# The causal mask of the softmax's diagonal steps: from GpSimd on the exponentials to TensorE in the score banks

### What does this kernel compute?

```python
xn = _layernorm(x)
q, k, v = split(xn @ c_attn_w.T)                 # 16 heads of 64, taken to 32 latents, rope on q and k
att = einsum('bhql,bhkl->bhqk', q_for_k, k_lat) * L ** (-0.5)
causal = jnp.tril(jnp.ones((T, T), dtype=bool))
att = jnp.where(causal[None, None], att, -jnp.inf)
att = jax.nn.softmax(att, axis=-1)
y = einsum('bhqk,bhkl->bhql', att, v_lat) @ l2o_w.T
s = y @ cproj_w.T
g = silu(ffn(xn))                                # gate, up, down, 3072 hidden
return x + s * g
```

### What was edited?

The two GpSimd instructions of each diagonal step, their semaphore and TensorE's wait for it are taken out. After the matmuls that add the negated row maximum, four more matmuls, one a head, add `mneg` transposed (weights `mneg`, moving data the identity, given twice) to the two blocks of 128 keys by 128 queries that the diagonal crosses. On these steps the semaphore that ScalarE's exponentials wait for is raised after the second and the fourth of the new matmuls.

```diff
@@ gpsimd_prog
-                if e[0] == "X":
-                    n = e[1]
-                    g, j, p = X_STEPS[n]
-                    if p == j:
-                        for hp in range(2):
-                            w = pT[n % 2][:, hp * 1024:(hp + 1) * 1024].rearrange(
-                                "p (h b q) -> p h b q", h=2, b=2)[:, :, :, 0:128]
-                            po.wait_ge(x_ev, 2 * n + hp + 1)
-                            po.affine_select(out=w, in_=w, pattern=[[0, 2], [0, 2], [1, 128]],
-                                             compare_op=ALU.is_ge, fill=0.0, base=0,
-                                             channel_multiplier=-1).then_inc(mask_p, 1)
@@ tensor_prog, scores
                     else:
-                        mm(bk[h][:, 0:256], sl, negm[h4, ns], False, True)
-                        ins = mm(bk[h][:, 256:384], sl, negm[h4, nd], False, True)
-                    if h % 2 == 1:
+                        mm(bk[h][:, 0:256], sl, negm[h4, ns], False, False)
+                        ins = mm(bk[h][:, 256:384], sl, negm[h4, nd], False, False)
+                    if p < j and h % 2 == 1:
                         ins.then_inc(x_mm, 1)
+                if p == j:
+
+                    for h in range(4):
+                        ins = mm(bk[h].rearrange("p (a q) -> p a q", a=2)[:, :, 0:128], cst("mneg"),
+                                 cst("ident").unsqueeze(1).broadcast_to([128, 2, 128]), False, True)
+                        if h % 2 == 1:
+                            ins.then_inc(x_mm, 1)
@@ tensor_prog, av
                 pe.wait_ge(x_ev, 2 * n + 2)
-                if p == j:
-                    pe.wait_ge(mask_p, 2 * diag_count[n])
```

More of the change, by code:

```diff
@@ L438, in build_nc @@
         x_ev = sem("x_ev")
-        mask_p = sem("mask_p")
         av_mm = sem("av_mm")
@@ L447, in build_nc @@
         add_v = sem("add_v")
-        diag_count = []
-        for (g, j, p) in X_STEPS:
-            diag_count.append((diag_count[-1] if diag_count else 0) + (1 if p == j else 0))
         def normalised(eng, tt):
```

### What does the profiler show before the change?

How to read it: one execution, slowest core, us unless ns; L and a number is a source line. 1 busy time by engine, 2 the same in 40 slices (tenths; PEclk the granted TensorE clock), 3 DMA queues, 4 the chain that set the end, 5 groups by cost and what they waited for, 6 DMA issues and landing times.

```text
span 1016.9 us, 22168 instructions; the slowest of 8 cores (1005.6 to 1016.9 us)
## 1 busy us (share of the span) xinstructions
PE 930.3 (91%) x8364; PEld 397.8 (39%) x8364; DVE 632.3 (62%) x888; ACT 464.7 (46%) x621; POOL 96.6 (9%) x173
## 2 busy tenths in 40 slices
PE   1767999999999999999999989999999999999885
PEld 1333444444444444433334334444444434444331
DVE  4435356588998999989999944225422631263568
ACT  1344333322222222222222257776767778667660
POOL 1000110000000000000000011012110212011010
PEclk9888999999999999999999979999999995999889
DMA  8942554001212222221222210110110114107425
GB/s 219 233 113 40 69 79 63 1 2 21 40 25 33 31 30 35 31 33 26 38 27 37 28 16 4 31 33 1 33 34 1 33 26 74 19 20 232 146 95 176
DMA packets 36375, 56.59 MB, mean 56 GB/s; under 512 B 3248, under 2 KB 19632, under 8 KB 36272
## 3 DMA queue, kind: packets, MB, share of 16 engines
q0 software_dynamic: 15120, 27.62, 18.9%
q1 hardware_dynamic: 21152, 27.55, 8.8%
HBM read 74.39 MB, written 8.39 MB: 81 GB/s over the span
## 4 chain that ended last, share of the span: by engine, by line
PE 79%; ACT 6%; DVE 6%; issue 5%; POOL 1%; DMA 1%; DVEq 0%; ACTq 0%; SPq 0%; POOLq 0%
PE PS L561 78%; ACT pT L1103 4%; POOL pT L554 1%; DVE hbuf L969 1%; DMA hbuf<-x 1%; DVE Dc L936 1%; PE PS L621 1%; DVE hbuf L820 1%; DVE Lc L924 1%; DVE hbuf L821 1%; DVE mp L900 0%; ACT hbuf L1064 0%; ACT L1130 0%; ACT L1056 0%; ACT pT L1130 0%
## 5 line engine op out<-in xcount | busy, mean ns | idle before, releaser
L561 PE MATMUL PS<-xnT,ring 128*128 128x512 bf16 x1536 | 366.6, 387 | 19.5 <-ACT pT L1130 17.4
L900 DVE TENSOR_REDUCE mp<-PS 128x2 f32<-128x1024 f32 (+3 forms) x320 | 326.0, 1061 | 46.1 <-PE PS L561 43.7
L1103 ACT ACTIVATE pT<-PS 128x1024 bf16<-128x1024 f32 (+1 forms) x288 | 264.4, 973 | 84.2 <-PE PS L561 83.2
L561 PEld LDWEIGHTS PS<-xnT,ring 128*128 128x128 bf16 x1536 | 142.3, 99 | 196.4 <-issue 56.2
L561 PE MATMUL PS<-hbuf,ring 128*128 128x512 bf16 x768 | 189.7, 387 | 0.4 <-DVE Dc L936 0.3
L1130 ACT ACTIVATE pT<-PS 128x512 bf16<-128x512 f32 x96 | 57.4, 598 | 150.2 <-PE PS L561 150.1
L1133 ACT ACTIVATE pT<-PS 128x512 bf16<-128x512 f32 x96 | 57.4, 598 | 140.0 <-PE PS L561 140.0
L561 PE MATMUL PS<-qT,kT 32*128 32x256 bf16 (+2 forms) x1280 | 93.7, 294 | 13.4 <-DVE hbuf L969 8.2
L561 PEld LDWEIGHTS PS<-hbuf,ring 128*128 128x128 bf16 x768 | 66.8, 99 | 89.8 <-issue 28.3
L916 DVE COPY Lc<-PS 128x256 f32<-128x256 f32 x32 | 13.6, 424 | 110.6 <-PE PS L561 110.5
L936 DVE COPY Dc<-PS 128x512 f32<-128x512 f32 x32 | 22.1, 692 | 92.4 <-PE PS L561 92.0
(11 more groups left out here) (73 smaller groups left out, 588.2 us busy)
## 6 DMA issues: line engine op xcount, KB each, us to landing
hbuf<-xT SPq DMA_DIRECT2D x32, 256.0 KB, 4.6
out<-hbuf SPq DMA_DIRECT2D x32, 256.0 KB, 2.3
ring<-wg POOLq DMA_DIRECT2D x24, 256.0 KB, 3.9
ring<-wu POOLq DMA_DIRECT2D x24, 256.0 KB, 4.5
hbuf<-wqkv POOLq DMA_DIRECT2D x24, 256.0 KB, 4.6
ring<-wd POOLq DMA_DIRECT2D x24, 256.0 KB, 5.1
hbuf<-x SPq DMA_DIRECT2D x8, 512.0 KB, 11.5
vS<-x SPq DMA_DIRECT2D x8, 512.0 KB, 17.4
```

Source lines behind the costliest of these rows:

```text
L561: return pe.matmul(out, lhsT, rhs, start=start, stop=stop, skip_group_check=True)
L900: ve.tensor_reduce(mp_buf(t, g)[:, 2 * hp:2 * hp + 2, c], pr[:, :, 0:N], AX.X, ALU.max).then_inc(m_v, 1)
L1103: sc.activation(pT[n % 2][:, hp * 1024:(hp + 1) * 1024].rearrange("p (h q) -> p h q", h=2)[:, :, 0:N], PS[:, b * 512:(b + 2) * 512].rearrange(
```

### How long did it take before?

| | |
|---|---|
| median of 3 runs | 1016.11 us (1015.31 to 1152.88) |
| the profiled execution's own time | 1018.4 us |
| its span, slowest core (core 7) | 1016.9 us |
| spans of the 8 cores | 1005.6 to 1016.9 us |
| mean granted TensorE clock of the cores | 0.961 to 0.978 |
| TensorE busy | 930.3 us (91%) |
| ScalarE busy | 464.7 us (46%) |
| VectorE busy | 632.3 us (62%) |
| GpSimd busy | 96.6 us (9%) |
| GpSimd's masking (L554) | 64 instructions, 40.7 us, 637 ns each |

### What was expected?

TensorE was taken to bound the softmax stage; 15 us of mask matmuls less 5.2 us of waits for GpSimd gave about +9.5 us, predicted as 1025 us, 8 times in 10 between 1019 and 1032.

### What happened to the run time?

Slower: a run takes 0.67% more time than it did.

The changed kernel took 1023.59 us (median of 12 runs, 1019.73 at the lowest) against 1016.38 us of the kernel before in the same runs: ratio 1.0067, 95% interval 1.0051 to 1.0084, so 7 us slower, which is under 1% but clear of the noise.

What follows compares the result with a forecast made beforehand.

Steps and rivals of the forecast that it cites:

- The price of the masks: Softmax stage, diagonal steps: four 256-column mask matmuls cost TensorE 0.44 us a step, 14.0 us for 32, say 15 us.
- an allowance for the clock: Softmax stage: in stretches at a lower granted clock the masks cost somewhat more than 14.0 us, say 15 us.
- The switch of weights: At the mask matmuls on TensorE: the switch hides, as in the row-maximum stage, so width alone counts.
- The waits that go: Softmax stage: TensorE's 5.2 us of waits for GpSimd's masking, in 13 of the diagonal steps, go.
- The 1% that the chain of waits gave it: Strongest way to end not slower: GpSimd's masking holds 1% of the span, some 10 us; if that goes, about 1018 us.
- Hardly any new wait for ScalarE: Diagonal steps: exponentials start up to 0.44 us later, but a 637 ns masking is gone, so hardly any new TensorE wait.
- The sum: Whole kernel: 15 us of masks less 5.2 us of waits, about +9.5 us, 1025.5 us.

### Why was the prediction right?

The main cause of the slowdown is TensorE's own time. The four mask matmuls of a diagonal step stand in TensorE's stream, which bounds the softmax stage, and cost 0.475 us a step: with no masking at all, 15 diagonal steps at full clock took 192.66 us, with the change's masks 199.79 us. For 32 steps that is 15.2 us. What the change removes from GpSimd was worth less, some 3 us in that stretch, since it only counted where TensorE waited for it.

- **The price of the masks** was forecast as 0.44 us a step from the column time of other matmuls, 15 us in all with an allowance for the clock. Measured: 0.475 us a step, 15.2 us. Columns carry most of it: with masks of 128 instead of 256 columns the same stretch took 196.79 us, so 128 columns of one matmul cost 50 ns. The switch of weights was taken to hide in full, and probably it doesn't: four masks took 0.54 us of TensorE's timeline, 0.1 us more than the columns forecast. Some 0.06 us a step of that fell into time in which TensorE would have waited (its time outside matmuls in the stretch fell from 6.96 us without any masking to 6.04). So the fit of 15 and 15.2 us is partly luck: at full clock 14.0 us were forecast, and the 1 us added for a lower clock happens to cover what columns left out. The page "TensorE: Matmul & The Clock Gate" of the Trainium skill (section "Back-to-back issue gap") gives the columns over 2.4 GHz plus 2.5 ns as the spacing of isolated matmuls at full clock, an estimate of 109 ns for 256 columns. The trace agrees, though its matmuls stand in a stream: 100 ns (twice the 50 ns) from the halved masks, and 109 ns from longer groups of matmuls in the kernel before, at a granted clock of 1.00.
- **The waits that go** were read as 5.2 us, from the view of waits up to 970 us; over the whole execution they are 6.0 us. The kernel without any masking gained 3.07 us in the same 15 steps (195.73 to 192.66), which held 3.1 us of these waits, and scaled to 32 steps that makes 6.5 us. For the whole time it measured 1012.16 us, ratio 0.9956 (0.9940 to 0.9971), some 4.5 us. So here the view of waits gave about the price of GpSimd's work. The 1% that the chain of waits gave it (some 10 us) overstated it; the likely reason, not tested, is that the chain counts the work itself along the path and not what its absence would save.
- **Hardly any new wait for ScalarE**, it was said, although the exponentials start later. So it was: 4.9 us of such waits in the stretch before, 4.7 us after.
- **The sum** was 15 - 5.2, which is 9.8 and was given as about +9.5 us; the likeliest time was 1025 us. At full clock it holds: the stretch grew by 4.26 us on the mean of the cores (195.55 to 199.81), and 4.26 x 32 / 15 = 9.1 us. The measured change, 7.2 us, is 2 us less. The record points to the granted clock as the missing term, by a correlation and not by a test; the prediction took it as a cost (the masks at the lower level) and not as something that might move. Over ten executions each, the mean granted clock of the cores was 0.969 before (in a later batch of executions) and 0.973 after. In those of before, cores at 0.963 took 1014.2 us on average and cores at 0.974 to 0.975 took 1008.0 us, so 0.004 is worth about 2 us. Cores at the same clock, 0.974 to 0.975, took 1008.0 us before and 1016.6 after: 8.6 us apart, near the sum. In the two profiled executions the shortfall lies at the start of the softmax stage. On the mean of the cores the stage began 1.4 us sooner after (its first score matmul at 587.6 us before, 586.2 after), which the change has no part in; and from there to the 2nd copy of the denominators took 12.0 us before and 10.9 after, though two masked steps lie there. From 590 to 595 us the granted clock of the cores was 0.50 to 0.75 before and 0.74 to 1.00 after.
- **My own later expectation that failed** was that of the masks added on top of GpSimd's masking: 1031 us expected, 1024.34 us measured (ratio 1.0087, 1.0060 to 1.0114). The two costs overlap: with the masks in the stream GpSimd's masking starts only 0.33 us later in a step and TensorE's next sums 0.54 us later, and TensorE's waits for GpSimd fell from 3.1 to 1.8 us in the stretch. So the stretch grew by 5.19 us and not by 7.1, which makes 11.1 us for 32 steps. The whole grew by 8 us; the mean clock in that kernel was 0.975, which may be the rest. Its 1.8 us of waits were worth 1.13 us (its stretch of 200.92 us against 199.79 with the masks alone).

Open is whether the masks themselves raise the clock. The kernels with all the mask matmuls have the higher means (0.973 and 0.975; 0.970 without any masking, 0.972 with half the columns, from two executions), but the first steps of the softmax stage were quicker than before without any masking too (10.5 us against 12.0, mean of the cores), and nothing here varied the clock alone.

### What carries over to other kernels?

Work that moved from an idle engine to the one that bounds the stage cost nearly its full length there (7.13 of 8.05 us), and saved only about the waits that the bounding engine had for the idle one (3.07 us): price both per step before moving such work, the first by columns and what the timeline shows around them, the second by the view of waits, which can overstate (1.8 us of waits were worth 1.13 in the kernel masked twice). To compare variants that differ by less than a per cent, cut the traces at the same instruction in a stretch where every kernel has the full clock; here that resolved a few tenths of a microsecond, where whole runs scatter by several.

### What was not expected of the hardware?

The recorded length of a matmul says little about what it costs in a stream. Each mask is recorded with 273 ns (the median from 600 to 960 us of after), yet the 60 masks of 15 diagonal steps lengthened that stretch by only 119 ns each (7.13 us / 60), since matmuls overlap. The page "Trainium Kernel Development and Optimization" of the Trainium skill (section "Performance Expectations") warns that matmul busy time is a bad metric for how close a kernel is to roofline, because matmuls are pipelined. The overlap is seen here, but the busy time of a stretch at full clock was a fair guide: it rose by 8.05 us (185.70 without any masking, 193.75 after) where the stretch grew by 7.13. Over the whole execution it rose by only 5.7 us (930.3 to 936.0), but those two ran at mean clocks of 0.961 and 0.971 and can't be compared.

The first softmax steps run at the lower of the two clock levels, 1.2 GHz, for a while. Before them TensorE had waited 3.1 us for VectorE's last row maximum. From 590 to 595 us the granted clock of core 7 was 0.50 in the kernel before. The windows view of core 7 from 590 to 600 us, the kernel before first and then after, has the clock third from the end: 0.66 and 0.93. Some of this is only when the stage began in that execution (its first score matmul at 588.75 us before, 587.00 us after), but the steps themselves were slower too: from that matmul to the 2nd copy of the denominators 12.06 us before (588.75 to 600.81) and 10.91 after (587.00 to 597.91).

```profile
588.75 0.51 PE L561 MATMUL PS<-qT,kT 32*128 32x256 bf16 x8
...
590.00:600.00 10.00, 9.48 (x90) 3.37 (x88) 3.08 (x4) 5.91 (x7) 2.54 (x4) 0.66 0.01 2
```

```profile
587.00 0.51 PE L544 MATMUL PS<-qT,kT 32*128 32x256 bf16 x8
...
590.00:600.00 10.00, 10.00 (x142) 4.19 (x140) 4.76 (x8) 6.64 (x8) 0.00 (x0) 0.93 0.01 2
```
